# Attention scores from fp32 queries and keys: normalised by DVE out of PSUM, turned in fp32, biases by matmul, one sigmoid over two banks

## The diff under test

Q and K stay in PSUM until their inverse norms are known; DVE then normalises them from there, in fp32. They are turned as eight fp32 blocks of 128 columns a slot instead of 32 bf16 ones, and the odd heads of Q are kept a second time with the even ones set to zero, since a score matmul now takes 16 or 32 rows. ScalarE runs one sigmoid over two PSUM banks. The layernorm scale is folded into x1, the biases enter by a matmul of ones with three bf16 parts, and Wo and the logits are fp32 matmuls. GpSimd no longer normalises or splits.

```diff
@@ scores (PE)
-  for j in range(HALF // 2):
-      for u in range(2):
-          rows = slice(64 * u, 64 * u + 64)
-          mm = nc.tensor.matmul(bS[u][0:N, j * N:(j + 1) * N], kT[rows, b, half * 4 + j, :], qT[rows, b, half * 4 + j, :], ...)
+  for c in range(KC):
+      for odd in range(2):
+          for u in range(2):
+              first = 2 * HD * (2 * half + u)
+              rows = slice(first, first + HD * (1 + odd))
+              mm = nc.tensor.matmul(bS[0:N, u, (2 * c + odd) * N:(2 * c + odd + 1) * N], qkT[rows, b, KC + c, :],
+                                    (odd_qT if odd else qkT)[rows, b, c, :], start=True, stop=True)
@@ project_qk (PE)
+  nc.tensor.matmul(bQK[b][0:N, :], m.ones[:, 0:N], m.bias_rows[:, 0:GATE_AT], start=True, stop=False, ...)
@@ order of PE in a slot
   if has_a:
-      turn(0, 1, q["kT_done"])
+      turn(1)
+      scores(a, 0, 0)
   if has_o:
       collapse(o, 1)
-  if has_a:
-      scores(a, 0, 0)
-      turn(1, 0, q["qT_done"])
@@ Wo and logits (PE), KC fp32 matmuls each in place of product()'s six bf16 ones
+  def exact(out, lhsT, b, w, cols, first=True):
+      for kc in range(KC):
+          mm = nc.tensor.matmul(out, lhsT[:, b, kc, :], w[:, kc, cols], ...)
@@ ACT
-  nc.scalar.copy(qT[:, b], kt_ps); ... nc.scalar.copy(kT[:, b], kt_ps); keep_high(0); keep_high(1)
+  nc.scalar.copy(qkT[:, b], qkT_ps)
+  nc.scalar.activation(odd_qT[:, b], qkT_ps[:, 0:KC], ACT.Copy, scale=m.odd)
-  act.activation(sig[0:N, half, u], bS[u][0:N, 0:4 * N], ACT.Sigmoid, ...)      # for u in range(2)
+  act.activation(sig[0:N, b, half], bS[0:N, :, 0:4 * N], ACT.Sigmoid, ...)
-  nc.scalar.activation(qk_sq[0:N, b], qk[0:N, b], ACT.Square)
+  nc.scalar.activation(qk_sq[0:N, b], bQK[b][0:N, :], ACT.Square)
@@ POOL
-  for i, done in enumerate(("qn_q_ready", "qn_k_ready")):                       # after inv_ready
-      for b in range(PAIR): qk part *= norm
-  split_rest(nc.gpsimd, 0); split_rest(nc.gpsimd, 1)
@@ DVE
-  scaled_qk(b): qk[0:N, b] = bQK[b] * was + bias_qk
-  x2T[:, :, 1] = xT_ps - x2T[:, :, 0]
-  cTs[:, b, 0] = cT; cTs[:, b, 1] = cT - cTs[:, b, 0]
+  ln_scale = now[NV1] * now[NR2]; undo = now[NR2] * squares[NR2]
   x1, x2
+  def normalise(b):                                                             # between x2 and gate_q
+      v.tensor_tensor(qn[0:N, b], bQK[b][0:N, :], now[NQK part].to_broadcast(...), ALU.mult).then_inc(q["qn_ready"], 1)
   gate_q, h2, ...
```

More of the change, by code:

```diff
@@ L52 @@
 QKV = 2 * D + D + 2 * HEADS
+GATE_AT, OUT_AT, BIASES = 2 * D, 2 * D + 2 * HEADS, 2 * D + 2 * HEADS + D
 WCH = 1024
@@ L157, in prepare_and_tokenise @@
         tok = sb("tok", [P, 2, D], F32)
[L158 to L161, removed]
+        bias = sb("bias", [P, E * D // P], F32)
+        bias_rest = sb("bias_rest", [P, E * D // P], F32)
+        bias_parts = sb("bias_parts", [P, 3, E * D // P], BF16)
+        biases = sb("biases", [P, BIASES], F32)
+        bias_high = sb("bias_high", [P, BIASES], BF16)
+        bias_mix = sb("bias_mix", [P, BIASES], F32)
+        ZEROS = E * ROWS * 2 // P // 4
+        zeros = sb("zeros", [P, ZEROS], F32)
         ps_tok = [ctx.enter_context(nc.psum_tensor(f"ps_tok{i}", [P, 512], F32)) for i in range(2)]
@@ L200, in _ @@
             load(sp, 2)
-            for dst, src in ((w_raw[:], dram["w_qk"]), (ln_w[:], dram["ln_w"]), (ln_b[:], dram["ln_b"]),
+            for dst, src in ((biases[:, OUT_AT:], dram["bo"].partition_broadcast(P)), (w_raw[:], dram["w_qk"]), (ln_w[:], dram["ln_w"]), (ln_b[:], dram["ln_b"]),
                              (bias[:], dram["biases"]),
@@ L206, in _ @@
             load(sp, 3)
-            for dst, src in ((w_all[:, :, 2 * D:3 * D], dram["w_v"]), (w_out[:], dram["w_o"]), (w_gate[:], dram["w_g"])):
+            for dst, src in ((w_all[:, :, 2 * D:3 * D], dram["w_v"]), (m.w_out[:], dram["w_o"]), (m.w_gate[:], dram["w_g"])):
                 sp.dma_start(dst, src).then_inc(w_in, 16)
@@ L320, in copy_constants, with project_biases, split_bias_rows @@
                 st.mark(nc.vector.memset(m.placed[:], 0.0))
-            def keep_biases():
+            def project_biases():
                 dve.wait_ge(bias_done, 1)
-                st.do(nc.vector.tensor_copy(m.bias_qk[:], ps_bias[:, :]))
+                st.do(nc.vector.tensor_copy(biases[:, 0:GATE_AT], ps_bias[:, :]))
                 for i in range(2):
-                    st.mark(nc.vector.tensor_tensor(by_head(gated, 0, i), m.bias_qk[:, i * D:(i + 1) * D].rearrange("p (h d) -> p h d", d=HD),
+                    st.mark(nc.vector.tensor_tensor(by_head(gated, 0, i), biases[:, i * D:(i + 1) * D].rearrange("p (h d) -> p h d", d=HD),
                                                     g_row[:, i, :].unsqueeze(1).to_broadcast([P, HEADS, HD]), ALU.mult))
                 st.settle()
-                st.mark(nc.vector.tensor_reduce(m.bias_gate[:], gated[:, 0, :].rearrange("p (h d) -> p h d", d=HD), AX.X, ALU.add))
+                st.do(nc.vector.tensor_reduce(biases[:, GATE_AT:OUT_AT], gated[:, 0, :].rearrange("p (h d) -> p h d", d=HD), AX.X, ALU.add))
+            def split_bias_rows():
+                st.do(nc.vector.tensor_copy(bias_high[:], biases[:]))
+                st.mark(nc.vector.tensor_scalar(bias_mix[:], bias_high[:], m.ident_f[:, 0:1], None, ALU.mult))
+                st.do(nc.vector.tensor_tensor(biases[:], biases[:], bias_high[:], ALU.subtract))
+                st.do(nc.vector.tensor_copy(bias_high[:], biases[:]))
+                st.mark(nc.vector.scalar_tensor_tensor(out=bias_mix[:], in0=bias_high[:], scalar=m.ident_f[:, 1:2], in1=bias_mix[:], op0=ALU.mult, op1=ALU.add))
+                st.do(nc.vector.tensor_tensor(biases[:], biases[:], bias_high[:], ALU.subtract))
+                st.mark(nc.vector.scalar_tensor_tensor(out=m.bias_rows[:], in0=biases[:], scalar=m.ident_f[:, 2:3], in1=bias_mix[:], op0=ALU.mult, op1=ALU.add))
             for half in range(2):
@@ L351, in _ @@
                 if c == 8:
-                    split_out()
-                if c == 9:
                     copy_constants()
-            keep_biases()
+                if c == 10:
+                    project_biases()
+            split_bias_rows()
             st.settle()
@@ L435, in fusion_attention @@
         x1T = sb("x1T", [P, PAIR, 2, KC, N], BF16)
[L436 to L440, removed]
+        qn = sb("qn", [P, PAIR, 2 * D], F32)
+        qkT = sb("qkT", [P, PAIR, 2 * KC, N], F32)
+        odd_qT = sb("odd_qT", [P, PAIR, KC, N], F32)
+        ln_scale = sb("ln_scale", [P, PAIR], F32)
+        ln_undo = sb("ln_undo", [P, 2, PAIR], F32)
+        sig = sb("sig", [P, PAIR, 2, 2, KC * 2, N], F32)
         vg = sb("vg", [P, PAIR, D + 2 * HEADS], F32)
@@ L443, in fusion_attention @@
         gate_q = sb("gate_q", [P, PAIR, HEADS, HD], F32)
-        v_pad = sb("v_pad", [P, PAIR, HEADS, 2 * HD], F32)
-        cT = sb("cT", [P, KC, N], F32)
-        cTs = sb("cTs", [P, PAIR, 2, KC, N], BF16)
+        v_pad = sb("v_pad", [P, PAIR, HALF, 3, HD], F32)
+        cg = sb("cg", [P, KC, N], F32)
+        cT = sb("cT", [P, PAIR, KC, N], F32)
         h2 = sb("h2", [P, PAIR, D], F32)
-        x2T = sb("x2T", [P, PAIR, 2, KC, N], BF16)
+        x2T = sb("x2T", [P, PAIR, KC, N], F32)
         w_stage = sb("w_stage", [P, WCH], F32)
@@ L463, in fusion_attention @@
         sig_bias = sb("sig_bias", [P, 1], F32)
-        bT, bQK0, bQK1, bV, bKT, bS0, bS1, bC = [pb(n) for n in ("bT", "bQK0", "bQK1", "bV", "bKT", "bS0", "bS1", "bC")]
-        bQK, bS = [bQK0, bQK1], [bS0, bS1]
+        bT, bQK0, bQK1, bV, bKT, bC = [pb(n) for n in ("bT", "bQK0", "bQK1", "bV", "bKT", "bC")]
+        bS = ctx.enter_context(nc.psum_tensor("bS", [P, 2, 512], F32))
+        bQK = [bQK0, bQK1]
         xT_ps = bT[:, 0:PAIR * KC * N].rearrange("p (b k n) -> p b k n", b=PAIR, k=KC)
-        kt_ps = bKT[:, :].bitcast(BF16)[:, 0:HALF * N].rearrange("p (j n) -> p j n", j=HALF)
+        qkT_ps = bKT[:, 0:2 * KC * N].rearrange("p (c n) -> p c n", c=2 * KC)
         lg_ps = bT[:, 4 * N:4 * N + PAIR * E]
@@ L545, in product @@
                 return mm
+            def exact(out, lhsT, b, w, cols, first=True):
+                for kc in range(KC):
+                    mm = nc.tensor.matmul(out, lhsT[:, b, kc, :], w[:, kc, cols], start=first and kc == 0, stop=kc == KC - 1, skip_group_check=not first)
+                return mm
             def ranks():
@@ L561, in slot, with turn @@
                 has_p, has_a, has_o, has_r = ok(PROJ, SLOTS), ok(ATT, SLOTS), ok(OUT, SLOTS), ok(ROUTE, SLOTS)
-                def turn(b, which, done):
+                def turn(b):
                     n = 2 * a + b
[L566 to L580, removed]
@@ L582, in scores @@
-                def scores(pair, b, half):
-                    n = 8 * pair + 4 * b + 2 * half
-                    if half == 0:
-                        pe.wait_ge(q["kT_ready"], 2 * pair + b + 1)
-                    for u in range(2):
-                        if late(n + u, 2):
```

(158 more changed lines are left out.)

91 lines of the change are left out of this document (26 added, 65 removed).

## What the kernel has to compute

```python
h = concatenate([tokenise(x, W), txt], axis=1)          # (64, 102, 256)
# attention on layernorm(h), which normalises once more inside
x_norm = (x - mu) / sqrt(var + 1e-5) * ln_w + ln_b
q = l2norm(heads(x_norm @ Wq)); k = l2norm(heads(x_norm @ Wk)); v = heads(x @ Wv)   # 16 heads of 16
resonance = sigmoid((q @ k.T - 0.29514) * 15.0)
modulation = resonance * (q @ gq)[..., :, None] * (k @ gk)[..., None, :]
h = h + (modulation @ v) @ Wo + bo
h = h + moe(layernorm(h))                               # 8 experts, best two of a token, exact GELU
```

## Where the time went without the edit

| what | value |
|---|---|
| profiled execution | 1530.39 us, span 1528.5 us |
| PE busy, whole span | 1268.6 us (83%) |
| DVE / ACT / POOL busy, whole span | 1009.3 / 684.5 / 728.6 us |
| 300 to 700 us: four DVE idle entries of the waits | 20.6 us for bQK, 10.9 us "issue" ahead of the gates, 8.3 us for Wo, 6.3 us for the collapse's gates |
| 80 to 780 us: busy PE / DVE / ACT / POOL | 542.06 / 580.26 / 426.15 / 377.45 us, PE clock 0.79 |
| 850 to 1528 us: busy PE / DVE | 662.75 / 356.44 us, PE clock 0.99 |

### Profiler output for the unedited kernel

The page is one execution under the profiler, slowest core; times in us unless marked ns, Lnnn a source line. Parts: engine busy times, 40 slices in busy tenths (PEclk is TensorE's granted clock), DMA queues, the critical chain, the costliest instruction groups (busy, mean ns, idle before and its releaser), DMA issues. The chain is left out here.

```text
span 1528.5 us, 39823 instructions
## 1 busy us (share of the span) xinstructions
PE 1268.6 (83%) x12458; PEld 1013.9 (66%) x12459; DVE 1009.3 (66%) x2802; ACT 684.5 (45%) x1368; POOL 728.6 (48%) x723
## 2 busy tenths in 40 slices
PE   7378877777787777787821999999999999999996
PEld 6256665555555555565611888888888888888885
DVE  6588888887878888788761554555455555545553
ACT  4276666656656565656500333333333333333331
POOL 0244445546465564747354344444544444444443
PEclk9678778778877787878655999999999999999998
DMA  7212112212221221221110222222322232222232
GB/s 251 63 43 62 52 44 59 62 45 52 57 55 38 59 61 37 56 60 43 24 18 15 36 45 43 50 42 44 46 47 44 42 48 45 45 44 49 42 44 32
DMA packets 73390, 78.27 MB, mean 51 GB/s; under 512 B 26646, under 2 KB 63321, under 8 KB 73308
## 3 DMA queue, kind: packets, MB, share of 16 engines
q0 software_dynamic: 26464, 30.64, 12.9%
q1 hardware_dynamic: 45036, 44.99, 10.6%
q10 hardware_dynamic: 1808, 1.64, 0.3%
HBM read 45.85 MB, written 31.30 MB: 50 GB/s over the span
## 5 line engine op out<-in xcount | busy, mean ns | idle before, releaser
L1234 ACT ACTIVATE act_f<-bH,b 128x256 f32<-128x256 f32 x464 | 194.4, 470 | 435.5 <-PE bH L1212 435.5
L1152 POOL DMA_INDIRECT out_rows<-y,to_id x116 | 193.1, 1665 | 340.1 <-DMA out_rows<-y,to_id 173.1
L1212 PE MATMUL bH<-xT,w_ffn_hi 128*128 128x256 bf16 x1856 | 309.8, 274 | 1.7 <-DVE xT L1267 1.7
L1273 DVE CAST act_hi<-act_f 128x512 bf16<-128x512 f32 x232 | 99.9, 431 | 292.0 <-ACT act_f L1234 287.1
L1199 PE MATMUL bY<-w_ffn_hi,act_hi 128*128 x928 | 254.3, 274 | 0.1
L1212 PE MATMUL bH<-xT,w_ffn_lo 128*128 128x256 bf16 x928 | 254.3, 274 | 0.0
L1199 PE MATMUL bY<-w_ffn_lo,act_hi 128*128 x928 | 253.0, 273 | 0.0
L1199 PE MATMUL bY<-w_ffn_hi,act_lo 128*128 x928 | 253.0, 273 | 0.0
L1212 PEld LDWEIGHTS bH<-xT,w_ffn_hi 128*128 x1856 | 182.4, 98 | 24.0 <-issue 2.1
L828 POOL DMA_INDIRECT table_rows<-entry,slot_i x128 | 139.1, 1086 | 57.6 <-issue 39.7
L1274 DVE TENSOR_TENSOR act_lo<-act_f,act_hi 128x512 bf16<-128x512 f32 x232 | 160.6, 692 | 7.9
(11 more groups left out here) (194 smaller groups left out, 2550.0 us busy)
## 6 DMA issues: line engine op xcount, KB each, us to landing
w_stage<-in_w_ffn SPq DMA_DIRECT2D x32, 512.0 KB, 3.8
out_rows<-h SPq DMA_DIRECT2D x32, 204.0 KB
xln_rows<-x SPq DMA_DIRECT2D x32, 204.0 KB
h<-in_txt SPq DMA_DIRECT2D x32, 154.0 KB
pat<-in_patches SPq DMA_DIRECT2D x12, 384.0 KB, 5.3
table_rows<-entry,slot_i POOLq DMA_INDIRECT x128
x<-xln_rows,from_id POOLq DMA_INDIRECT x116, 2.8
out_rows<-y,to_id POOLq DMA_INDIRECT x116
```

The lines of the kernel that those rows point to most:

```text
L1152: nc.gpsimd.indirect_dma_start(dram["out"], bass.IndirectOffsetOnAxis(ap=to_id[:, k % 2, h:h + 1], axis=0), y[:, k % 2, h], None, compute_ ...
L1212: mm = nc.tensor.matmul(bH[b][:, f * TILE:(f + 1) * TILE], lhs, xT[:, at, p, kc, :], start=i == 0, stop=i == len(parts) - 1)
L1234: ins = nc.scalar.activation(act_f[:, 2 * b + f, :], bH[b][:, f * TILE:(f + 1) * TILE], ACT.Gelu, bias=m.b1[:, bass.ds(e * FC + (2 * b + f ...
L1273: st.do(v.tensor_copy(act_hi[:, at, part], act_f[:, part]))
```

## Expected

DVE was taken to bound the attention slot: 2.9 + 1.5 - 1.5 = 2.9 us off its path, about 1 us back for TensorE's order, leaves 1.9 us; 32 slots give 61 us, less 3 us for bias: 1475 us, 1428 to 1528.

## On the chip

Change in run time: +1.1%.

The changed kernel took 1543.81 us (median of 4 runs, 1542.38 to 1546.86) against 1531.35 us (1522.92 to 1533.8) before: a ratio of 1.0111, 95% interval 1.0078 to 1.0143. It became slower by 1.1%. Three engines lost work, and the time went up.

A forecast was written before the change was run, and what follows sets the result against it.

The forecast's parts named there:

- a saving of 1.9 us a slot: Attention slot: DVE's path loses 2.9 us, longer TensorE order takes about 1 us back; 32 slots give 61 us.
- DVE bounds the slot, so what it loses the slot loses: Attention slot of 22.2 us: DVE runs almost without a break, TensorE waits for its x1, gate_q and low x1T.
- The normalisation ahead of gate_q costs 1.5 us, and freeing x1 and x2 of GpSimd gives 1.5 us back: DVE, per slot: normalisation moved ahead of gate_q and x1T adds 1.5 us; scalings no longer slowed by GpSimd return 1.5 us.
- A group of score matmuls, four a slot, costs 0.9 us: TensorE, attention: each of four fp32 score groups priced at 0.9 us against 0.39 us in bf16, 2 us more in all.
- The loss of overlap, 1.6 us a group: Way to slower (slower: 0.13): fp32 score row groups don't overlap, TensorE bounds at about 23 us a slot, 1560 us.
- The longer bias preparation costs 3 us: Bias preparation becomes longer, costing some 3 us against the 61 us saved over 32 slots.
- The collapse behind a score group: TensorE's longer order in a slot, collapse after a score group, takes about 1 us back from DVE's 2.9 us.

## Review

### Why the prediction was wrong

The prediction was 1475 us, by a saving of 1.9 us a slot; measured were 1543.81 us.

**The main cause of the slower time is fetched code, which the sum left out.** The change does not make TensorE's loop of four slots much larger (1684 records a round against 1673) but moves it in the program. From then on it no longer stayed loaded: 31 blocks of code instead of 5 came in between 300 and 640 us, and at each of three jumps back TensorE stood 4.8 to 5.2 us instead of 0.2 us. With that loop moved on by 156 records (one-column matmuls ahead of it), DVE's by 32 memsets, and nothing in either changed, fetches and stands of TensorE were gone and the kernel took 1526.42 us, level with the kernel before (0.9999, 0.997 to 1.0027). That is 17 us, and all of the loss (the kernel before took 1526.87 us in that session). Moving DVE's loop alone did nothing (1543.67 us).

The Trainium skill, "Runtime: NRT & Kernel Launch", section "Instruction fetch mechanics", says that TensorE's store holds 128 KiB of code, 2048 instructions, and is refilled in blocks of 16 KiB, and that a taken branch to a target outside the current window of two blocks has to wait for its fetch. The trace agrees with the wait, at 5 us, and with the size of a block (31 packets, 0.51 MB), but not with the window: the kernel before jumps back over 1673 records in 0.2 us and fetches nothing there. Why one place of a loop of under 1700 records stays and another doesn't remains open.

**"DVE bounds the slot, so what it loses the slot loses": this step failed, and with it the 1.9 us a slot.** DVE did lose its work. With the attention of both kernels written out, so that no loop and no jump is left, its busy time from slot 1 to slot 31 was 433.7 us against 543.5 us, 3.7 us a slot less, and TensorE's was 536.1 us against 494.0 us, 1.4 us a slot more. These slots became only 0.35 us shorter each (624.7 against 635.1 us in all), and the two kernels took 1510.55 and 1521.23 us: the change itself is worth 10.7 us. DVE waited instead, 59.2 us for h alone between 300 and 700 us. That wait grew to 66.1 us in a kernel that was 22 us faster, so it did not set the slot. What did was in part TensorE's order (gate_q, collapse, turning, projection, scores, second projection): putting the copy of gate_q ahead of the normalisations gave those 22 us.

That DVE alone bounded the slot before was not shown either. It was the busiest engine (333.2 of 400 us), and TensorE did wait for its gate_q and x1, but longer for ScalarE's copy of the turned keys and its sigmoid, which the prediction did not name; a wait for the low part of x1T is not in the list. The kernel before, 300 to 700 us:

```profile
PE bS L592 <- ACT kT L760: 20.7, 18, 3.7
PE bC L613 <- ACT sig L726: 20.7, 8, 5.3
PE bC L604 <- DVE gate_q L1053: 17.2, 13, 2.0
...
PE bT L537 <- DVE x L1042: 14.0, 11, 2.5
```

**"The normalisation ahead of gate_q costs 1.5 us, and freeing x1 and x2 of GpSimd gives 1.5 us back": the first half held in kind, the second failed.** Moving the copy of gate_q ahead of the normalisations, and nothing else, took the written-out kernel from 1510.55 to 1488.42 us, 22 us or 0.7 us a slot, so the normalisation was on the path. In the trace the gain stands in TensorE's busy time (536.1 to 512.5 us from slot 1 to slot 31 for the same matmuls, at a clock of 0.93 instead of 0.89), while its idle time stayed (88.6 and 87.2 us): without the stand of 1.8 us for gate_q the clock stayed at 2.4 GHz in slots where it had fallen to 1.2 GHz behind it; no run tells whether the shorter stand alone did that. The prediction had no term for the clock. The relief of x1 and x2, measured in the changed kernel with its loop, is 0.14 us a slot: the x1 scaling fell from 691 to 410 ns each, but the x2 scaling rose from 655 to 866 ns, twice a slot each. GpSimd's subtraction of the expert weights, which had fallen on the cast of the collapse, now falls on x2 in some slots. Timeline of the changed kernel written out, DVE and GpSimd:

```profile
456.77 0.73 DVE L984 TENSOR_SCALAR x<-h,mv,ln_scale 102x256 f32<-102x256 f32 x2
457.28 2.21 POOL L821 TENSOR_TENSOR w_ffn_lo<-w_stage,w_ffn_hi 128x1024 bf16<-128x1024 f32 x1 [0.80 <-ACT w_ffn_hi L768]
457.42 2.58 DVE L991 TENSOR_SCALAR x<-h,mv,inv 102x256 f32<-102x256 f32 x2
```

The pair of x2 scalings (L991) takes 2.58 us beside GpSimd and 0.73 us without (the pair at 501.48 us of the changed kernel with its loop). The contention did not go; part of it moved from the cast at the slot's end to the x2 scaling, ahead of the normalisations and gate_q.

**"A group of score matmuls, four a slot, costs 0.9 us": right, 0.98 us measured.** The loss of overlap, 1.6 us a group, that was named as the way to a slower kernel did not come. What the four groups cost the slot is smaller than their length. With bf16 scores the written-out kernel took 9.4 us less, and its slots from 1 to 31 took as long as with fp32 scores (625.6 and 624.7 us). TensorE was busy 38.1 us less in them and stood 39 us more, for x1 above all, and between 300 and 700 us it was granted 0.82 of the clock instead of 0.90.

**"The longer bias preparation costs 3 us": not seen.** The x1 scaling of slot 0 starts at 51.69 us against 52.28 us before, that of slot 1 at 67.91 against 66.02 us, and that of slot 2 at 81.89 against 82.15 us, so the 1.9 us of slot 1 are made up one slot later.

Of the 69 us between forecast and measurement, writing out the loop takes back 33 us (17 of which the shifted loop shows to be fetched code; some 10 went with a higher clock in slots without a jump, for a reason that is open; the kernel before gains 6 us by it too), the order of gate_q and the normalisations 22 us more, and bf16 scores instead of fp32 ones at most 9 us, none of it in the slots from 1 to 31. The last two were not run together. The collapse behind a score group and an earlier load of h were not tried, and what remains is open.

### What to carry to other kernels

An engine with a long loop (here 1684 records) can lose microseconds at each jump back when an edit moves the loop in the program. Look at the queues that bring code, and at "issue" idle right behind the jump, before explaining a small slowdown by the edit's work; shifting the loop with its work unchanged tells the two apart in one run. When a bound engine is relieved, follow the next engine's order, not the largest wait: here a wait of 59 us was free, and the order behind one of 32 us was worth 22 us. Read the granted clock beside the waits: a stand of 1.8 us came with 3.4 us at half the clock behind it, and nearly all that the new order gave back stands in busy time at a higher clock.

### What the runs showed of the hardware that was not expected

- TensorE's branch at the end of a loop of 1684 records lasted 4.8 to 5.2 us, or 0.2 us with 156 records more ahead of it.
- DVE, whose loop has 336 to 365 records, stood 3.6 us to 7.0 us at every jump back in all looped kernels. All of the loop cost the kernel before 6 us (1526.87 us in that session with it, 1521.23 us without).
- The same matmuls of a slot ran at 1.2 GHz or at 2.4 GHz. In one slot of the kernel after, the granted clock was 0.50 from 597 to 609 us and 1.00 from 612 to 619 us, and the slot took 25.9 us where another of its kind took 23.0 us. Around the start of the slow stretch TensorE had stood 2.75 us for x1 and 1.61 us for gate_q.
- With fp32 score matmuls TensorE was busier and its clock higher than with bf16 ones, 0.90 against 0.82 between 300 and 700 us, and the slots took the same time.
